# Selective scan in a fused decoder layer: channels kept on partitions from the product with B to the gated output

**Profile.** The page is one execution under the profiler, slowest core; times in us unless marked ns, Lnnn a source line. Parts: engine busy times, 40 slices in busy tenths (PEclk is TensorE's granted clock), DMA queues, the critical chain, the costliest instruction groups (busy, mean ns, idle before and its releaser), DMA issues. The chain is left out here.

```text
span 1146.1 us, 14550 instructions; the slowest of 8 cores (1122.9 to 1146.1 us)
## 1 busy us (share of the span) xinstructions
PE 889.9 (78%) x4638; PEld 617.1 (54%) x4638; DVE 787.4 (69%) x1894; ACT 594.8 (52%) x1150; POOL 541.2 (47%) x537
## 2 busy tenths in 40 slices
PE   0653998579997799986799777863737589989884
PEld 0212776477765676665677566532314355656653
DVE  5796755986688976679977898449331436656764
ACT  3384789975868775769777667323102022112110
POOL 0047578896665685665697776400020212221220
PEclk9875999988776699978899877985877889999997
DMA  6004134132231141232142312126020010010000
GB/s 170 0 0 133 39 97 96 51 101 65 74 90 48 46 114 43 74 90 56 37 121 74 92 55 56 47 90 178 15 64 0 1 33 1 1 51 1 19 1 37
DMA packets 23659, 67.61 MB, mean 59 GB/s; under 512 B 4571, under 2 KB 6044, under 8 KB 22816
## 3 DMA queue, kind: packets, MB, share of 16 engines
q1 hardware_dynamic: 23006, 65.18, 20.7%
q10 hardware_dynamic: 578, 1.51, 0.6%
HBM read 56.33 MB, written 10.36 MB: 58 GB/s over the span
## 5 line engine op out<-in xcount | busy, mean ns | idle before, releaser
L1552 POOL TENSOR_TENSOR arena<-arena 128x512 f32<-128x512 f32 x256 | 325.8, 1285 | 122.2 <-DVE arena L1457 118.3
L1457 DVE TENSOR_TENSOR_SCAN arena<-arena,psum 128x512 f32<-128x512 f32 x256 | 300.0, 1207 | 82.2 <-ACT arena L1295 41.7
L1097 PE MATMUL psum<-arena 128*128 128x128 f32 x1024 | 179.7, 305 | 67.2 <-DVE arena L1457 32.6
L1097 PEld LDWEIGHTS psum<-arena 128*128 128x128 f32 x1024 | 134.9, 157 | 109.8 <-issue 57.0
L1295 ACT ACTIVATE arena<-arena 128x508 f32<-128x508 f32 x256 | 175.4, 715 | 6.9 <-DVE arena L1457 6.8
L1118 PE MATMUL psum<-arena 128*128 128x128 f32 x1024 | 173.2, 298 | 0.0
L1284 ACT ACTIVATE arena<-arena 128x256 f32<-128x256 f32 x384 | 166.4, 501 | 12.5 <-PE psum L1097 12.4
L1118 PEld LDWEIGHTS psum<-arena 128*128 128x128 f32 x1024 | 138.2, 157 | 0.5 <-issue 0.5
L1559 POOL TENSOR_TENSOR arena<-arena 128x256 f32<-128x256 f32 x128 | 79.7, 623 | 14.3 <-PE psum L1097 14.2
L2026 POOL TENSOR_SCALAR arena<-arena 128x4 f32<-128x4 f32 x20 | 4.9, 245 | 138.9 <-DVE arena L1888 138.9
L1754 PE MATMUL psum<-arena 128*128 128x512 f32 x128 | 61.8, 644 | 1.4 <-ACT arena L1845 1.4
(11 more groups left out here) (232 smaller groups left out, 1513.6 us busy)
## 6 DMA issues: line engine op xcount, KB each, us to landing
arena<-bc_scratch SPq DMA_DIRECT2D x64, 512.0 KB, 4.8
arena<-in_xT_dram SPq DMA_DIRECT2D x4, 512.0 KB, 6.0
bc_scratch<-arena SPq DMA_DIRECT2D x8, 256.0 KB
arena<-in_x_dram SPq DMA_DIRECT2D x4, 512.0 KB, 5.7
x_scratch<-arena SPq DMA_DIRECT2D x4, 512.0 KB, 5.5
arena<-in_w_dram SPq DMA_DIRECT2D x2, 1024.0 KB
arena<-x_scratch SPq DMA_DIRECT2D x4, 512.0 KB, 5.4
out_dram<-arena SPq DMA_DIRECT2D x4, 512.0 KB, 2.6
```

The lines of the kernel that those rows point to most:

```text
L1097: mm = pe.transpose(bx_slot(i, u)[:, b * L:(b + 1) * L], su[:, at, b, u % 2], ident)
L1457: dve.tensor_tensor_scan(ring[:, slot(i, u)], decays[:, (i * C * NS + u) % DECAYS], bx_slot(i, u), 0.0, ALU.mult, ALU.add).then_inc(S["sca ...
L1552: pool.tensor_tensor(h, h, Cb[:, rows_of(i, u) % PAIRS, state(u) % 2], ALU.mult).then_inc(S["hc"], 1)
```

**Timings so far.**

- time, median of 2 runs: 1139.86 us (1132.87 to 1146.85)
- time of the profiled execution: 1147.87 us
- its span, slowest core: 1146.1 us
- TensorE busy: 889.9 us, 78%
- VectorE busy: 787.4 us, 69%
- ScalarE busy: 594.8 us, 52%
- GpSimd busy: 541.2 us, 47%
- stage of the 256 scans: about 113 to 725 us
- granted clock, mean of 160 to 720 us: 0.853
- TensorE busy, 160 to 720 us: 475.7 of 560 us

**Computes.**

```python
dt, Bm, Cm = jnp.split(x_dbl, [dt_rank, dt_rank + d_state], axis=-1)
dt = jax.nn.softplus(jnp.einsum('blr,dr->bld', dt, dt_proj_w) + dt_proj_b)
deltaA = jnp.exp(dt[..., None] * A)
deltaBx = dt[..., None] * Bm[:, :, None, :] * xs[..., None]

def step(h, inputs):
    dA, dBx, c = inputs
    h = dA * h + dBx
    y = jnp.einsum('bdn,bn->bd', h, c)
    return (h, y)
...
y = ys.transpose(1, 0, 2) + D * xs
y = y * jax.nn.silu(z)
return jnp.einsum('bld,ed->ble', y, out_proj_w)
```

**Patch.** The turned u is stored twice, each copy with half of the tokens set to zero, and B stands in diagonals of 64 columns (128 tokens folded onto them) that GpSimd makes once a block. A unit is now 2 states by 2 sequences, and its product is four fp32 matmuls of u against those diagonals. The sum over states is a product with the identity instead of a transpose, so that y and z have channels on partitions, and y isn't turned back. The turned u has one buffer and not two; the second half of it is made in the block that uses it. The ring has 8 slots and not 10.

```diff
-                g = u // 2
-                if u % 2 == 0:
-                    need(pe, "su_a", i, g + 1)
-                    need(pe, "su_p", i, g + 1)
+                c, p = chunk_of(u), pair_of(u)
+                o = bx_slot(i, u).rearrange("p (n b t) -> p n b t", n=2, b=2)
+                need(pe, "diag", i, p + 1)
+                need(pe, "uT", i, c + 1)
                 j, w = before(i, u, SLOTS)
                 need(pe, "scan", j, w + 1)
-                at = (i * C * NS // 2 + g) % SCALED
-                for b in range(G):
-                    mm = pe.transpose(bx_slot(i, u)[:, b * L:(b + 1) * L], su[:, at, b, u % 2], ident)
+                for b in seqs_of(u):
+                    for h in range(2):
+                        mm = pe.matmul(o[:, :, b % 2, HALF * h:HALF * h + HALF], uT[:, c, h, b * P:(b + 1) * P],
+                                       diag[:, 2 * p:2 * p + 2, b], start=True, stop=True)
                 mm.then_inc(S["bx"], 1)
...
-                    pe.matmul(y, none[0:1], ones[0:1][:, None, :].to_broadcast([1, G, P]), start=True, stop=False)
-                    for b in range(G):
-                        pe.matmul(y[:, b * P:(b + 1) * P], xs[par][:, c, b * L:(b + 1) * L], diag_d[:, c],
-                                  start=False, stop=False)
-                for b in range(G):
-                    mm = pe.matmul(y[:, b * P:(b + 1) * P], ring[:, slot(i, u), b * L:(b + 1) * L], ident,
-                                   start=False, stop=n == NS - 1 and b == G - 1, is_transpose=True)
+                    pe.matmul(y, diag_d[:, c], xs[par][:, c], start=True, stop=False)
+                cols = slice(seqs_of(u)[0] * L, seqs_of(u)[0] * L + 2 * L)
+                for n in range(2):
+                    mm = pe.matmul(y[:, cols], ident, ring[:, slot(i, u), 2 * n * L:2 * (n + 1) * L], start=False,
+                                   stop=u == last_unit(c) and n == 1)
                 mm.then_inc(S["nsum"], 1)
...
-                elif name[:2] == "yt":
-                    c = int(name[-1])
-                    ps = bank(f"y{c}")
-                    need(pe, "yg", i, c + 1)
-                    for b in range(G):
-                        mm = pe.transpose(ps[:, b * L:(b + 1) * L], yg[:, c, b * P:(b + 1) * P], ident)
-                    mm.then_inc(S["yt_mm"], 1)
...
-                    act.copy(uT[par][:, c], tile_ps(name)).then_inc(S["uT"], 1)
+                    if c == 0:
+                        need(act, "vsum", i, 1)
+                        act.wait_ge(masked, 4)
+                    elif c == 2:
+                        need(act, "bx", i - 1, C * NS)
+                    for half in range(2):
+                        a = act.activation(uT[:, c, half], tile_ps(name), ACT.Identity, scale=mask[:, half:half + 1])
+                    a.then_inc(S["uT"], 1)
...
-                    for b in range(BY_ACT):
-                        a = act.activation(scaled[:, b], u_t[:, :, b * P:(b + 1) * P], ACT.Identity, scale=by[:, b])
-                    a.then_inc(S["su_a"], 1)
...
-                    pool.tensor_tensor(scaled[:, mine].rearrange("p b k d -> p k b d"),
-                                       u_t[:, :, BY_ACT * P:].rearrange("p k (b d) -> p k b d", d=P),
-                                       by[:, mine][:, None].to_broadcast([P, 2, G - BY_ACT, P]), ALU.mult)\
-                        .then_inc(S["su_p"], 1)
+            def make_diag(i, p):
+                if i == NB or p >= NS // 2:
+                    return
+                need(pool, "bt", i, 1)
+                need(pool, "bx", i - 1, 2 * NS + 4 * p + 4)
+                n = slice(2 * p, 2 * p + 2)
+                by = bT[i % 2].rearrange("p b n -> p n b")[:, n]
+                pool.tensor_tensor(diag[:, n].rearrange("p n b j -> p (n b) j"),
+                                   half_ident[:, None, :].to_broadcast([P, 2 * G, HALF]),
+                                   by[:, :, :, None].to_broadcast([P, 2, G, HALF]), ALU.mult).then_inc(S["diag"], 1)
```

**Effect.** Run time went up by 11.2%.

The change makes the kernel slower: the ratio of its time to the kernel before is 1.1118, 95% interval 1.1058 to 1.1178. The changed kernel took 1265.4 to 1269.6 us, and the profiled execution 1266.65 us with a span of 1264.9 us. The median over 12 executions is 1307.84 us, because in half of them one die had a lower granted clock, some 0.80 to 0.86 where the other had 0.91; the ratio and all other times from here on leave such executions out.

The account below looks back on a forecast made before the run. TensorE was taken to bound the stage, the recurrence of pass 1. From 1140 us, 280 of added work less 70 of waits and 55 of clock gave 1295; predicted 1290 us, 8 in 10 between 1215 and 1355.

Parts of the forecast that it names:

- That an ordinary fp32 product costs twice a transpose: TensorE steps of pass 1's recurrence: an ordinary fp32 product is issued as two instructions, a transpose as one.
- The size of the product with B: New B step of each unit on TensorE: eight instructions of 128 columns, about 1.0 us.
- The net work: TensorE in pass 1's recurrence: 60 us more a block, 240 over four blocks, 280 at the stage's mean clock.
- The clock: TensorE's granted clock in the stage: uninterrupted work might lift it from 0.86 to about 0.92, giving 55 us.
- The waits: TensorE in the stage idles 15%, some 90 us; shorter waits were to give 70 back.
- ScalarE's relief: ScalarE in the stage loses its scalings, 44.2 us of 180; this frees no TensorE time but shortens its waits.
- The sum: Whole kernel: 1140 + 280 - 70 - 55 = 1295 us.
- The way to end not slower: TensorE's diagonal or identity products cost one instruction, waits shrink: about 1110 us; faster by over 2% had chance 0.03.

**Why the prediction was right in its direction and off in its terms.**

The main cause is TensorE's added work in the stage that it bounds. A unit's two steps, transposes before at 0.43 us each, became ordinary fp32 products of 0.89 and 0.87 us: 0.89 us more for each of 256 units. Making only that part of the change in the kernel before, the same transposes as ordinary products, gave 1279 us, against 1266 us for the whole change. Taking it out of the changed kernel, so that both steps had as many instructions as before, gave 1127 us, level with the kernel before or 1% under.

- **That an ordinary fp32 product costs twice a transpose** was read from the D term and the input projection in the trace before, and held: eight instructions for the product with B, four of 256 columns for the sum. The Trainium skill, page "FP8 and Floating Point Precision", section "TensorE Precision Notes", says that true fp32 takes four passes through the array. The trace agrees in the total: 512 columns take two instructions of 0.43 us, and an estimate from that page with 2.4 GHz is 4 x 512 / 2.4 = 853 ns, 0.85 us.
- **The size of the product with B** was set at 1.0 us and is 0.89 us. It had been taken from a group of eight whose weight loads spanned 0.97 us, a duration and not the distance from one group to the next. The net work was put at 240 us at full clock. It is 0.89 x 256 less some 15 for y's turn and the D term, about 213 us; an estimate from busy time times clock is 687.6 x 0.96 - 503.7 x 0.91 = 202 us on core 4, whose clock was not lowered before the change, and 209 us on the slowest cores. The clocks are rounded to 0.01, which leaves some 5 us open in each. The 240 us were then divided by 0.86, the clock of the slowest core before. On cores 0, 4 and 5 of the same execution the stage had 0.91, and 202 us at that clock are 222 us, not 280.
- **The clock** was to give back 55 us by rising from 0.86 to 0.92. On core 4 it rose from 0.91 to 0.96, by nearly as much: 660 us of full-clock work at 0.91 would take 725 us where 688 were spent, so 38 us came back. On the slowest cores it looks like 0.86 to 0.97 and 87 us, but about half of that is a low clock that only the slowest cores, 2 and 3, had before the change: in 40 us of it core 3's TensorE was busy for 39.69 at 0.79. That less broken work goes with a higher clock agrees with all the runs. Nothing of the product forms is needed for it: with each transpose of the kernel before issued twice, the clock also became 0.97 and the time 1266 us.
- **The waits** were to give back 70 of some 90 us, with ScalarE's relief as the reason. This is the step that failed, in its size and in its reason. Idle time fell from 90 to 43 us on core 4, 47 given back. But with the same transposes as ordinary products in the kernel before, where ScalarE kept all of its scalings, it fell to 30 of 734 us. And in the changed kernel with both steps back at four instructions, where ScalarE had its relief, TensorE idled 100 of 592 us, more than before the change. So the added work filled the waits, and the relief did not. What was left in the kernel after was largely not ScalarE's to end: 24.5 us of it was TensorE waiting for a scan to free a bank of products and 10.8 us waiting for the softmax on VectorE before the next scores, as this list of TensorE's waits in the kernel after shows:

```profile
PE psum L1084 <- DVE arena L1442: 24.5, 20, 3.3
PE psum L1019 <- DVE arena L1402: 10.8, 4, 4.5
PE psum L963 <- ACT arena L1166: 2.3, 3, 0.8
```

- **ScalarE's relief itself**, some 140 us of work, shows no gain here. The kernel before with ordinary products keeps that work and is only 13 us slower than the whole change, and some 15 us of TensorE's time, for the turning of y and the pieces of the D term, account for that. That the relief is worth nothing by itself isn't shown, because no run has it without the new order, buffers and ring.
- **The sum** of the forecast terms was 280 - 55 - 70 = 155 us. On core 4 they are 222 - 38 - 47 = 137 us, by which the stage grew. That it comes out is no check, as the growth is the growth of busy time less the loss of idle time; what the runs test is each term. All three terms had been set too large. That 1290 us stood only 24 us above the measured 1266 us is thus in part luck: the work was some 60 us too large, and what was to come back some 40 us.
- **The way to end not slower**, a product with an identity or a diagonal at the price of a transpose, isn't how this chip ran it: the same operands in the same places cost 0.43 us a group with the transpose mode and 0.89 us without.

**What to carry to other kernels.**

A transpose and an ordinary fp32 product with the identity move the same data, but the product took twice as many instructions and twice the time (0.43 and 0.89 us a group); before replacing transposes by products to save a turn elsewhere, multiply that difference by how often the inner loop runs. Here the change freed some 140 us of ScalarE and four turns of y a block, and paid with over 200 us on the engine that bounded the stage. When the bounding engine gets more work, take its idle time and its clock into the sum: of 222 us at the old clock, 85 came back that way. And read the clock before on more than the slowest core, as one core can have had a lower one for another reason.

**What the runs showed of the hardware.**

- The granted clock of the stage followed how unbroken TensorE's work was, whatever its kind, on a core whose clock nothing else lowered. This is core 4 of each kernel, from the first scan to the last; that the idle time is what sets the clock is argued from this order, not shown.

| kernel | stage, us | TensorE idle | granted clock |
|---|---|---|---|
| after, product as transposes without B, sum by transposes | 592.3 | 100.5 us, 17% | 0.90 |
| before | 593.4 | 89.7 us, 15% | 0.91 |
| after, product as transposes without B | 653.8 | 72.5 us, 11% | 0.94 |
| after, sum by transposes | 662.2 | 67.1 us, 10% | 0.94 |
| after | 730.2 | 42.6 us, 6% | 0.96 |
| before, every transpose twice | 720.7 | 32.3 us, 4% | 0.97 |
| before, ordinary products | 734.2 | 29.8 us, 4% | 0.97 |

- Idle time isn't the only thing that lowers it. On core 3 of the kernel before the stage had 0.86 with TensorE idle 14% of it, and 40 us in which TensorE was busy 39.69 us had 0.79, while other cores of the same execution had 0.91 over the stage. Windows of the kernel after with 37.66 to 40 us busy had 1.00, the level of 2.4 GHz, so the 0.65 of core 3 before, in a window with 37.16 us busy, is not to be put down to idle time alone.
- Through idle time and clock a change of TensorE's work is damped both ways: the change cost 127 us (1266 less 1266 / 1.1118) and not the over 200 us of work that it added, and taking one step back gave 77 or 69 us where its instructions are worth 118 or 112.
- An ordinary product with 128 columns is hardly dearer per column than one with 256, although it loads twice the weights: 0.89 us for eight of 128 columns against 0.87 us for four of 256.
